# A graph layer's 100,000 edges in 782 tiles of 128 in place of 800 of 125, with the index arrays turned on the chip

**Profiler page.** How to read it: one execution, slowest core, us unless ns; L and a number is a source line. 1 busy time by engine, 2 the same in 40 slices (tenths; PEclk the granted TensorE clock), 3 DMA queues, 4 the chain that set the end, 5 groups by cost and what they waited for, 6 DMA issues and landing times.

```text
span 3200.7 us, 47573 instructions
## 1 busy us (share of the span) xinstructions
PE 2562.2 (80%) x10455; PEld 1777.7 (56%) x10456; DVE 1616.3 (50%) x2925; ACT 993.6 (31%) x2564; POOL 2235.5 (70%) x1846
## 2 busy tenths in 40 slices
PE   4749999999999978884586677787888889824998
PEld 2427776667766654442354455565666677623443
DVE  5702222222222248888854555555666667667232
ACT  1302222222222210002354455454655656500111
POOL 7287778777777777788777877777877777600454
PEclk9969999999999999996699999988998989956999
DMA  5342111111111123331566667777777777730111
GB/s 151 110 111 38 29 29 29 30 31 29 29 29 29 32 70 102 99 97 40 136 172 172 175 183 183 183 184 183 192 190 186 200 195 201 181 112 0 44 51 38
DMA packets 276650, 342.28 MB, mean 107 GB/s; under 512 B 164903, under 2 KB 184078, under 8 KB 276468
## 3 DMA queue, kind: packets, MB, share of 16 engines
q0 software_dynamic: 218592, 227.11, 31.5%
q1 hardware_dynamic: 52189, 97.76, 9.4%
q10 hardware_dynamic: 5812, 16.77, 1.6%
HBM read 286.69 MB, written 55.25 MB: 107 GB/s over the span
## 4 chain that ended last, share of the span: by engine, by line
PE 47%; DMA 18%; DVE 13%; POOL 8%; issue 8%; DVEq 3%; ACTq 1%; SPq 0%; ACT 0%; POOLq 0%
PE ps L633 46%; DMA R<-val_tab,src_i 10%; POOL R L587 8%; DMA work<-in_x_dram 5%; DMA xm_tab<-work 2%; DMA tb<-tb 1%; DVEq L241 1%; DVE work L1322 1%; DVE R L1438 1%; DVEq L1438 1%; DVE work L1532 1%; PE ps L920 1%; DVE work L1478 1%; DVE R L1475 1%; DVE R L1473 1%
## 5 line engine op out<-in xcount | busy, mean ns | idle before, releaser
L633 PE MATMUL ps<-R,work 125*125 (+3 forms) x5240 | 1657.9, 471 | 260.1 <-DVE R L1438 209.3
L633 PEld LDWEIGHTS ps<-R,work 125*125 125x125 f32 (+2 forms) x5240 | 982.3, 195 | 840.9 <-issue 709.9
L545 POOL DMA_INDIRECT R<-el_tab,src_i x800 | 1005.8, 1257 | 338.0 <-issue 338.0
L587 POOL DMA_INDIRECT R<-val_tab,src_i x800 | 985.1, 1231 | 275.9 <-issue 200.1
L1438 DVE TENSOR_TENSOR R<-R,ps (+1 forms) x800 | 521.0, 693 | 139.1 <-DVE ps L1427 131.8
L1096 ACT ACTIVATE work<-work 125x125 f32<-125x125 f32 x900 | 277.8, 309 | 482.8 <-PE ps L633 457.7
L633 PE MATMUL ps<-work,R 128*128 128x250 f32 x1600 | 358.5, 382 | 49.1 <-DVE work L1262 49.1
L1093 ACT ACTIVATE work<-work,negdst 125x125 f32<-125x125 f32 x900 | 353.5, 393 | 74.5 <-issue 46.3
L633 PEld LDWEIGHTS ps<-work,R 128*128 128x128 f32 x1600 | 308.2, 194 | 86.1 <-issue 49.2
L1427 DVE COPY ps<-R (+1 forms) x401 | 70.1, 175 | 289.1 <-POOLq L593 216.1
L1274 DVE TENSOR_TENSOR R<-ps,R 125x512 f32<-125x512 f32 x50 | 34.6, 692 | 353.8 <-PE ps L633 353.8
(11 more groups left out here) (251 smaller groups left out, 2161.8 us busy)
## 6 DMA issues: line engine op xcount, KB each, us to landing
work<-in_x_dram SPq DMA_DIRECT2D x50, 500.0 KB
R<-el_tab,src_i POOLq DMA_INDIRECT x800
R<-val_tab,src_i POOLq DMA_INDIRECT x800, 6.0
val_tab<-R SPq DMA_DIRECT2D x50, 253.9 KB
work<-R SPq DMA_DIRECT2D x25, 500.0 KB, 3.5
xm_tab<-work ACTq DMA_DIRECT2D x25, 500.0 KB
work<-xm_tab SPq DMA_DIRECT2D x50, 250.0 KB
out_dram<-R SPq DMA_DIRECT2D x50, 250.0 KB
```

Source lines behind the costliest of these rows:

```text
L545: eng.indirect_dma_start(out=ELP[:, g, c, :], out_offset=None, in_=el_tab[:, :], in_offset=bass.IndirectOffsetOnAxis(ap=src_i[:, t:t + 1], ...
L587: eng.indirect_dma_start(out=ring[:, slot, :], out_offset=None, in_=val_tab[:, :], in_offset=bass.IndirectOffsetOnAxis(ap=src_i[:, 2 * u + ...
L633: return pe.matmul(o, l, r, start=start, stop=stop)
```

**Timings so far.**

| What | Value |
|---|---|
| time, median of 3 runs | 3,210.11 us (3,208.81 to 3,215.53) |
| time of the profiled execution | 3,202.52 us |
| its span | 3,200.7 us |
| TensorE busy | 2,562.2 us (80%), granted clock 0.915 on the mean |
| VectorE busy | 1,616.3 us (50%) |
| ScalarE busy | 993.6 us (31%) |
| GpSimd busy | 2,235.5 us (70%) |
| gathers of logits on GpSimd | 800, mean 1,257 ns |
| gathers of values on GpSimd | 800, mean 1,231 ns |
| DMA | 342.28 MB, 107 GB/s on the mean |

**Task.**

```python
def _L0_gnn_ref(feat, src, dst, W_src, b_src, W_dst, b_dst, W_val, b_val, attn_l, attn_r):
    ...
    el = jnp.einsum('nhf,hf->nh', feat_src, attn_l)
    er = jnp.einsum('nhf,hf->nh', feat_dst, attn_r)
    e = el[src] + er[dst]
    e = jnp.where(e >= 0, e, NEG_SLOPE * e)
    e_max = jax.ops.segment_max(e, dst, num_segments=N)
    e_max = jnp.where(jnp.isfinite(e_max), e_max, 0.0)
    exp_e = jnp.exp(e - e_max[dst])
    denom = jax.ops.segment_sum(exp_e, dst, num_segments=N)
    a = exp_e / jnp.maximum(denom[dst], 1e-16)
    msg = feat_v[src] * a[:, :, None]
    rst = jax.ops.segment_sum(msg, dst, num_segments=N)
    return rst.reshape(N, HEADS * OUT_FEATS)
```

**Modification.** The edges go in 782 tiles of 128 (the last of 32 edges and 96 empty places). The arrays are laid out for 784 tiles, 16 chunks of 49; for the two tiles beyond the last edge nothing is gathered. The blocks of nodes stay at 125. The host's tables have 125 rows, so the kernel makes the new layout itself. The sources' table is turned by TensorE into the order of the edges, stored to DRAM, read back as 112 rows of 896 and turned again into 128 partitions. The targets are read as 112 rows of 896 and turned once; the empty places get a target that no block has.

```diff
+B = 128
+CT = -(-E // (NCH * B))
+CL = CT * B
+NT = NCH * CT
+EQ = NT * B
+NE = -(-E // B)
+NI = 7
+NR = NT // NI
+REST = E - (NR - 1) * NI * B
...
# SyncE, behind the first six loads of x
+            eng.wait_ge(S["consts_ready"], 2)
+            eng.wait_ge(S["edge_rows"], 4)
+            n_ = (NI - 1) * 128 * P
+            eng.dma_start(src_nat[0:n_].rearrange("(j p n) -> p j n", p=128, n=P), src_turned[:, 0:NI - 1, :]).then_inc(S["idx_loaded"], 16)
+            eng.dma_start(src_nat[n_:E].rearrange("(p n) -> p n", n=P), src_turned[0:(E - n_) // P, NI - 1, :]).then_inc(S["idx_loaded"], 16)
+            eng.dma_start(src_nat[E:EQ].rearrange("(p n) -> p n", p=1), blank[0:1, 0:EQ - E]).then_inc(S["idx_loaded"], 16)
+            eng.wait_ge(S["idx_loaded"], 64)
+            eng.dma_start(src_rows, src_nat.rearrange("(p n) -> p n", p=NR)).then_inc(S["idx_loaded"], 16)
...
+                eng.wait_ge(S["edge_psum"], 2)
+                eng.dma_start(dst_i[0:NR - 1, :], dst[0:E - REST].rearrange("(p n) -> p n", n=NI * B)).then_inc(S["heads_in"], 16)
+                eng.dma_start(dst_i[NR - 1:NR, 0:REST], dst[E - REST:E].rearrange("(p n) -> p n", p=1)).then_inc(S["heads_in"], 16)
...
# GpSimd
-            for u in range(ET // 2):
+            for u in range(NE // 2):
                 eng.wait_ge(S["tile_free"], 2 * u + 2)
                 gather_pair(u)
...
# TensorE
+            pe.wait_ge(S["edge_rows"], 1)
+            for j in range(NI):
+                n_ = min(128, ET - 128 * j)
+                last = pe.transpose(ps[0:n_, 4 + j // 4, (j % 4) * P:(j % 4) * P + P], src_f[:, 128 * j:128 * j + n_], ident[0:P, 0:P])
+            last.then_inc(S["edge_psum"], 1)
+
+            def turn_rows(rows_, b):
+                for i in range(NI):
+                    last = pe.transpose(ps[:, b + i // 4, (i % 4) * NR:(i % 4) * NR + NR], rows_[:, B * i:B * i + B], ident[0:NR, 0:NR])
+                last.then_inc(S["edge_psum"], 1)
...
                     turn(g, b)
+                    if isinstance(g, int) and g == 1:
+                        pe.wait_ge(S["row_ready"], 1)
+                        pe.wait_ge(S["idx_loaded"], 80)
+                        turn_rows(src_rows, 6)
...
             last.then_inc(S["fold_psum"], 1)
+            pe.wait_ge(S["edge_rows"], 7)
+            turn_rows(negdst_rows, 4)
...
-                        m = mm(halves_of[0], onehot[s][0:P, :], row[:, 0:DV // 2], False, stop)
+                        m = mm(halves_of[0], onehot[s], row[:, 0:DV // 2], False, stop)
...
-                        mm(halves_of[1], onehot[s][0:P, :], row[:, DV // 2:DV], False, stop).then_inc(S["onehot_free"], 1)
+                        mm(halves_of[1], onehot[s], row[:, DV // 2:DV], False, stop).then_inc(S["onehot_free"], 1)
...
# ScalarE
+            act.dma_start(dst_i[0:P, 0:ET], srcT).then_inc(S["idx_loaded"], 16)
...
-            act.dma_start(src_i[:, :], srcT).then_inc(S["idx_loaded"], 16)
-            act.dma_start(dst_i[:, :], dstT).then_inc(S["idx_loaded"], 16)
...
# VectorE
             first_tile()
+            v.wait_ge(S["idx_loaded"], 16)
+            v.tensor_copy(src_f, dst_i[0:P, 0:ET]).then_inc(S["edge_rows"], 1)
             stats(0, 0, 0)
+            v.wait_ge(S["edge_psum"], 1)
+            keep_rows(src_turned[:, 0:4, :], 4, 0, 4 * P)
+            keep_rows(src_turned[:, 4:6, :], 5, 0, 2 * P)
+            keep_rows(src_turned[0:ET % 128, 6:7, :], 5, 2 * P, P, ET % 128)
...
                         fold_logit_weights()
+                        v.wait_ge(S["edge_psum"], 2)
+                        keep_rows(src_cols[:, 0:4, :], 6, 0, 4 * NR)
+                        keep_rows(src_cols[:, 4:7, :], 7, 0, 3 * NR)
...
-            v.tensor_scalar(negdst[:, :], dst_i[:, :], -1.0, None, ALU.mult).then_inc(S["negdst_ready"], 1)
+            v.wait_ge(S["er_started"], 16 * T + 16)
+            v.wait_ge(S["heads_in"], 80)
+
+            lo = 32 * ((NR - 1) // 32)
+            st.done(v.memset(negdst_rows[lo:NR, REST:NI * B], -NOBODY))
+            st.done(v.tensor_scalar(negdst_rows[lo:NR, 0:REST], dst_i[lo:NR, 0:REST], -1.0, None, ALU.mult))
+            v.tensor_scalar(negdst_rows[0:NR - 1, :], dst_i[0:NR - 1, :], -1.0, None, ALU.mult).then_inc(S["edge_rows"], 1)
+            v.wait_ge(S["edge_psum"], 3)
+            for i_, b_, n_ in ((0, 4, 4), (4, 5, 3)):
+                v.tensor_copy(negdst_cols[:, i_:i_ + n_, :], ps[:, b_, 0:n_ * NR].rearrange("p (i q) -> p i q", i=n_)).then_inc(S["negdst_ready"], 1)
```

More of the change, by code:

```diff
@@ L64, in block_tiles @@
 def block_tiles(k):
-    return NCH * (min(TB * k + TB, CT) - TB * k)
+    return sum(c * CT + g < NE for g in range(TB * k, min(TB * k + TB, CT)) for c in range(NCH))
 def logits_by(k):
@@ L161, in gps_layer @@
         xm_tab = dram("xm_tab", (N, D))
-        er_starts = dram("er_starts", (E, H))
+        er_starts = dram("er_starts", (EQ, H))
+        src_nat = dram("src_nat", (EQ,))
         R = sb("R", [128, R1W + R2W])
@@ L180, in gps_layer @@
         rcnt_ = rcnt[:, :]
-        EWLO = R2W - ET * H - 2 * H
-        EW = R2[0:P, EWLO:EWLO + ET * H].rearrange("p (t h) -> p t h", h=H)
-        EW2 = R2[0:P, EWLO:R2W].rearrange("p (u h) -> p u h", h=2 * H)
+        EWLO = R2W - NT * H
+        EW = R2[:, EWLO:R2W].rearrange("p (t h) -> p t h", h=H)
+        EW2 = R2[:, EWLO:R2W].rearrange("p (u h) -> p u h", h=2 * H)
         WS = [R2[:, 6400 + 2048 * i:8448 + 2048 * i].rearrange("p (k n) -> p k n", k=KC) for i in range(4)]
@@ L190, in gps_layer @@
         RLO = R1W + EWLO - RING * DV
-        ring = R[0:P, RLO:RLO + RING * DV].rearrange("p (s n) -> p s n", s=RING)
+        ring = R[:, RLO:RLO + RING * DV].rearrange("p (s n) -> p s n", s=RING)
         assert RLO >= 3 * CL and RLO + FIRST * DV > 4 * CL
-        ELP = R2[0:P, 0:ET * H].rearrange("p (g c h) -> p g c h", c=NCH, h=H)
-        ert = R2[0:P, 8448:8448 + ET * H].rearrange("p (g c h) -> p g c h", c=NCH, h=H)
+        ELP = R2[:, 0:NT * H].rearrange("p (g c h) -> p g c h", c=NCH, h=H)
+        ert = R2[:, 8448:8448 + NT * H].rearrange("p (g c h) -> p g c h", c=NCH, h=H)
         tops = rcnt_[0:TP, 0:TC].bitcast(INT32)
@@ L215, in gps_layer @@
         s_bd = R2[:, 14080:14592]
[L217 to L220, removed]
+        src_i = sb("src_i", [128, ET], INT32)
+        dst_i = sb("dst_i", [128, NI * B], INT32)
+        negdst_ = sb("negdst", [128, ET])
+        negdst = negdst_[:, 0:NT]
+        src_f = src_i[0:P, :].bitcast(FP32)
+        src_turned = dst_i[:, 0:NI * P].bitcast(FP32).rearrange("p (j n) -> p j n", j=NI)
+        src_rows = dst_i[0:NR, :].bitcast(FP32)
+        src_cols, negdst_cols = [a_.rearrange("p (q i) -> p i q", i=NI) for a_ in (src_i[:, 0:NT], negdst)]
+        elr_all = negdst_[0:P, :].rearrange("p (a t h) -> p a t h", a=2, h=H)
         ident = sb("ident", [128, 128])
@@ L234, in gps_layer @@
         kob = R1[:, 25512:26024].rearrange("p (c n) -> p c n", c=C)
-        blank = R1[0:P, 25000:25000 + 400]
+        blank = R1[:, 25000:25000 + CT * H]
         kvacc = sb("kvacc", [128, 2, 258])
@@ L241, in pairs_of @@
             _, v_ = nc.values_load_multi_w_load_instructions(pairs[0:1, bass.ds(c, LAG + 1)], engines=(eng_type,),
-                                                             min_val=0, max_val=ET // 2 - 1)
+                                                             min_val=0, max_val=NE // 2 - 1)
             return v_
@@ L270, in gps_layer @@
         attnT = [wk(3048 + 1000 * b, 1000).rearrange("p (k n) -> p k n", k=KC) for b in range(2)]
-        targets = [work[0:P, 5048 + 512 * b:5560 + 512 * b].rearrange("p (g c h) -> p g c h", c=NCH, h=H) for b in range(2)]
+        targets = [work[:, 5048 + 512 * b:5560 + 512 * b].rearrange("p (g c h) -> p g c h", c=NCH, h=H) for b in range(2)]
+        negdst_rows = work[0:NR, 4048:4048 + NI * B]
         ends, chunk_of, spread = wk(3700, 4), wk(3704, NCH), wk(3720, 4 * NCH).rearrange("q (k c) -> q k c", k=NCH)
-        candv, cfl, last_max, spare = wk(3784, 2 * NCH), wk(3816, 2), wk(3820, NB), wk(5500, TB * P)
+        candv, cfl, last_max, spare = wk(3784, 2 * NCH), wk(3816, 2), wk(3820, NB), wk(5500, TB * B)
         onehot = [wk(2112 + 128 * s, P) for s in range(2)]
@@ L283, in gps_layer @@
         thr = wk(3266, 1)
-        cmp = wk(3272, ET // 2)
+        cmp = wk(3272, NT // 2)
         cnt = wk(3674, 2)
@@ L319, in gps_layer @@
         ps = ctx.enter_context(nc.psum_tensor("ps", [128, 8, 512], FP32))
-        weights = ps[0:P, 5, :].rearrange("p (s h) -> p s h", h=H)
-        weights2 = ps[0:P, 5, :].rearrange("p (u h) -> p u h", h=2 * H)
+        weights = ps[:, 5, :].rearrange("p (s h) -> p s h", h=H)
+        weights2 = ps[:, 5, :].rearrange("p (u h) -> p u h", h=2 * H)
         def two(b, rows=128):
@@ L439, in _ @@
             eng.wait_ge(S["lq_psum"], G)
-            eng.dma_start(w_o, Wo.rearrange(wv4, p=128)).then_inc(S["wo_loaded"], 16)
```

(57 more changed lines are left out.)

35 lines of the change are left out of this document (16 added, 19 removed).

**Predicted.** The prediction took GpSimd's gathers of value rows to set the edge stage's pace. It summed 3,210 - 160 (edge stage) + 20 (turning sources and targets) = 3,070 us, with a range of 3,030 to 3,175 us.

**After the run.** The edit saved 6.3% of the run time.

The changed kernel takes 3,009.27 us (median of 8 runs, 3,002.84 to 3,015.99), the kernel before 3,210.65 us (8 runs, 3,205.77 to 3,216.11). The ratio is 0.9371 (95% interval 0.9357 to 0.9385): 201 us less.

A forecast was written before the change was run, and what follows sets the result against it.

The forecast's parts named there:

- GpSimd sets the edge stage's pace: Edge stage before: GpSimd's 1.23 us of descriptor work a tile plus about 0.3 us between gathers sets 1.54 us a tile.
- a higher mean: Edge stage: busy TensorE and denser transfers keep part of the gain, so 1.36 us a tile in place of 1.32.
- 128 rows cost less than 125, by a step at multiples of 16: Value gathers: row counts that are no multiple of 16 cost extra, so 128 rows take about 1.02 us.
- The sizes of the edge stage: Edge stage: 750 tiles at 1.36 us take 1,020 us in place of 1,180, 160 us less.
- the shorter logit gathers would give nothing: Logit gathers get shorter too, but the chain runs through TensorE there, so no gain.
- turning the indices would cost about 20 us: First 205 us: transposes, copies and a DRAM trip for sources, with the turned targets, add an allowed 20 us.
- the 38.7 us wait for a one-column transfer: End of the first 205 us: the kernel before already holds 38.7 us of waiting for one transfer.

**Why the direction was right and the size too small.**

**The main cause.** The kernel became 201 us faster above all because a GpSimd gather of 128 rows takes 0.96 us where one of 125 took 1.23, in the edge stage, whose pace GpSimd set by gathering the value rows. The forecast was 3,070 us, in a range of 3,030 to 3,175; measured were 3,009.3 us, and 3,210.7 before. With the kernel before changed in nothing but three more rows in each value gather, 800 tiles as ever, it took 3,050.1 us in place of 3,212.8: 163 us less. With value gathers of 125 rows put back into the changed kernel, it took 3,164.2 us in place of 3,009.3: 155 us more. So 155 to 163 of the 201 us are the row count of the gather. The traces say the same of the edge stage, from its first product to the next stage's first gather: 1,389.8 us before, 1,235.9 us with the longer gathers alone, 1,369.6 us in the changed kernel with gathers of 125 rows, 1,212.5 us in the changed kernel. So the row count gives 154 to 157 of the stage's 177 us, and 782 fuller tiles in place of 800 give 20 to 23 us. Another 9 us of the traces' 185 come ahead of the edge stage. There the zero fill of a DRAM table from 128 partitions in place of 125 gave 14 us (7 to 19) when it was the only thing changed (3,199.0 us).

**That GpSimd sets the edge stage's pace: right for the kernel before, and for the early part of the stage after.** Before, 66 and 64 gathers passed in 100 us with TensorE busy for 69 and 92 us of them. With one memset and its wait added behind each gather of the changed kernel, the gathers fell from 81 to 58 in 100 us and the time rose by 275 us, while each gather still took 0.96 us. The transfers' form can't be what holds the gain. Late in the changed kernel's stage TensorE takes part: it is busy for 90 us of 100 and the gathers fall from 81 to 74, as the prediction allowed for by a higher mean.

**That 128 rows cost less than 125, by a step at multiples of 16: right in this case, wrong as a rule.** The prediction saw that 112 rows took 0.97 to 1.00 us and 125 took 1.21, and named multiples of 16. A sweep of the logit gathers over row counts in the changed kernel (the table of logits zeroed first) gave 0.94 us for 128 rows, 1.00 for 126, 0.98 for 120, 1.21 for 125, 1.29 for 124, and 2.55 for 127. What orders all the counts, to 0.04 us, is the number of rows for each part when the count is split by its largest divisor up to 16: 125 makes 5 parts of 25, 128 makes 16 of 8, 127 one part of 127. The Trainium skill has that rule, in DMA: Bandwidth & Descriptors, section Why a DMA increments its semaphore by 16 and not by 1: a DMA is spread over the largest number of engines up to 16 that divides the slowest dimension of both its sides, with 127 partitions as its example of a single one. The Trainium skill names some direct copies issued from GpSimd as an exception there; these gathers are indirect. The sweep agrees, 2.55 us for 127 rows beside 0.94 for 128. That the parts are DMA engines was not seen gather by gather; it was argued from the rule.

**The sizes of the edge stage: somewhat small.** A gather was put at 1.02 us and took 0.96; the pace was put at 1.36 us a tile on the mean and was 1.32 (650 value gathers in 860 us), after 1.56 before (697 in 1,089 us). The stage was to give 160 us, tile count included. It gave 177 us in the traces.

**That the shorter logit gathers would give nothing: right.** They run beside the second stage, in which TensorE makes the projections. From its start to its last long run of products it took 952.6 us before and takes 952.4 us after.

**That turning the indices would cost about 20 us and nothing else would change ahead of the edge stage: wrong, and the step that failed.** It was a net gain. The second stage starts at 193.2 us in place of 204.8, and the edge stage still begins 9.1 us earlier. The prediction had read the 38.7 us wait for a one-column transfer as a sign that the first stage's end was delicate, and didn't ask what held that transfer up. It was the fill from 125 partitions in front of it on SyncE's queue, which for some 20 us moved 118 GB/s at a DMA share of 0.40. The change also made that fill start from 128 partitions, and the same window then moved 371 GB/s at a full share. Alone, that change brought the second stage's start to 185.3 us. In the changed kernel 7.9 us of this were lost again: the new loads of the targets stand between the fill and the transfer, and SyncE was done with the fill's issue 1.7 us later. The transposes, copies and the way through DRAM, which the prediction wanted to pay for, hardly delayed the second stage: SyncE began its weight loads at 157.5 us in place of 156.3. By the same rule of the Trainium skill a fill from 125 partitions would run on 5 of 16 engines, a share of 0.31 as an estimate. The trace agrees roughly: 0.40, with the logit gathers' own traffic in it, which alone made 0.10 (190 to 195 us, fill alone changed).

Together: 20 us expected as a loss ahead of the edge stage were 9 us of gain, 29 us of the 61 by which the forecast of 3,070 us was too high; 17 us more came from the edge stage. The other 15 us are near the 16 us by which the traces differ less than the medians do, and can't be assigned for sure. A part of them may lie ahead of the edge stage too. In the traces of two kernels that are the changed one up to there (gathers of 125 rows, and the added memset) the edge stage began at 1,558.7 and 1,561.7 us, 19 and 16 us earlier than before, where the changed kernel's own trace has 9. The range's low end lay 40 us below the forecast; without the 29 us ahead of the edge stage the measured time would have been 32 us below it and inside.

**What to carry to other kernels.**

Look at how the number of rows or partitions of a transfer divides before counting bytes. One that has a divisor near 16 (128, 126, 120, 112) is cheap; one that has not (125, 124, 127) costs GpSimd more for each gather, and slowed the one fill looked at here to 118 GB/s at a DMA share of 0.40. Three rows more in each gather, which nobody reads, made the kernel 163 us faster here, so a ragged tile can be padded on the gather's side alone, without touching the layout of the rest. And where a small transfer is long in the chain of waits, look at what its queue was given just before it: the price or the gain lies there.

**What the runs showed of the hardware.**

- A fill of 3.1 MB of DRAM from 125 partitions ran at 118 GB/s, DMA share 0.40; from 128 partitions the same window shows 366 to 371 GB/s at a full share.
- A gather of 127 rows takes GpSimd 2.55 us and one of 128 rows 0.94 us, in the same execution and from the same table. 126 rows take 1.00 us and 125 take 1.21 us.
- At 2,080 bytes a row, the gathers of 125 rows came with 10,499 packets under 512 bytes in 100 us for 66 gathers, 159 each; those of 128 rows with 1,287 for 81 gathers, 16 each:

```profile
DMA packets 14913, 17.50 MB, mean 175 GB/s; under 512 B 10499, under 2 KB 10499, under 8 KB 14911
```

```profile
DMA packets 6653, 21.81 MB, mean 218 GB/s; under 512 B 1287, under 2 KB 1287, under 8 KB 6651
```

  What these small packets carry stays open. The DMA engines' time for one gather (the share of the queue that GpSimd feeds, 0.646 before and 0.749 after, of 16 engines in 100 us) fell little by it: 0.646 x 1,600 / 66 = 15.7 us of DMA engine time before (0.125 for a row), 0.749 x 1,600 / 81 = 14.8 us after (0.116 for a row). For the 32-byte logit rows the packets for a gather hardly changed (2,048 for 65 gathers before, 2,505 for 80 after, 31 each) while GpSimd's time fell as for the values (1.257 to 0.962 us). So the extra small packets are hardly what made 125 rows dear on GpSimd; that is argued, not tested.
